# Local attention of a fused four-block kernel: masks added in VectorE's reduction, head squares summed in one VectorE instruction, q and k scaled in one GpSimd product

**Trace summary.** How to read it: one execution, slowest core, us unless ns; L and a number is a source line. 1 busy time by engine, 2 the same in 40 slices (tenths; PEclk the granted TensorE clock), 3 DMA queues, 4 the chain that set the end, 5 groups by cost and what they waited for, 6 DMA issues and landing times.

```text
span 996.7 us, 17642 instructions
## 1 busy us (share of the span) xinstructions
PE 822.9 (83%) x5004; PEld 530.4 (53%) x5004; DVE 755.4 (76%) x2830; ACT 600.3 (60%) x1515; POOL 486.2 (49%) x375
## 2 busy tenths in 40 slices
PE   5667778787787877767868999998986999999987
PEld 3524455555554545446625666666433766666633
DVE  1938899999999999722258999998236899999523
ACT  3665545455554555426576788777634777877652
POOL 4003677767777776853024555553034455555100
PEclk9677999999999999987998999999988999999989
DMA  6600000000000000000000000000000000000001
GB/s 216 186 0 0 1 2 1 0 1 0 0 0 0 0 0 0 1 1 0 1 0 1 1 0 0 0 0 1 0 1 0 2 0 0 0 0 1 1 1 42
DMA packets 17692, 11.55 MB, mean 12 GB/s; under 512 B 6083, under 2 KB 16749, under 8 KB 17517
## 3 DMA queue, kind: packets, MB, share of 16 engines
q1 hardware_dynamic: 15932, 11.02, 3.5%
q10 hardware_dynamic: 1712, 0.01, 0.1%
HBM read 9.98 MB, written 1.05 MB: 11 GB/s over the span
## 4 chain that ended last, share of the span: by engine, by line
PE 37%; DVE 25%; ACT 20%; issue 14%; POOL 1%; DVEq 1%; DMA 1%; SPq 0%; ACTq 0%; POOLq 0%
PE PS L915 26%; DVE arena L1497 12%; ACT arena L821 8%; PE PS L1195 4%; ACT arena L684 4%; PE PS L919 4%; DVE nmx L1623 3%; DVE arena L1591 2%; PE PS L1162 2%; DVE cand L1479 2%; ACT arena L834 1%; ACT rstd L577 1%; DVE PS L1483 1%; ACT rstd L580 1%; DVE arena L1593 1%
## 5 line engine op out<-in xcount | busy, mean ns | idle before, releaser
L684 ACT COPY arena<-PS 128x512 f32<-128x512 f32 x256 | 131.8, 599 | 143.3 <-PE PS L915 143.3
L438 POOL TENSOR_TENSOR arena<-arena 128x1024 f32<-128x1024 f32 x64 | 151.0, 2359 | 113.1 <-DVE arena L1497 113.1
L915 PE MATMUL PS<-ZA,ZB 64*128 64x512 f32 x512 | 132.9, 635 | 80.1 <-DVE arena L1497 54.6
L1497 DVE SCALAR_TENSOR_TENSOR arena<-PS,thr,arena 128x1024 f32<-128x1024 f32 x128 | 158.5, 1279 | 26.5 <-ACT arena L684 23.7
L821 ACT ACTIVATE arena<-PS,nmx 128x192 f32<-128x192 f32 x256 | 103.7, 431 | 35.0 <-DVE nmx L1623 35.0
L915 PEld LDWEIGHTS PS<-ZA,ZB 64*128 64x128 f32 x512 | 51.1, 192 | 121.4 <-issue 121.4
L495 POOL TENSOR_TENSOR arena<-arena 128x512 f32<-128x512 f32 x64 | 64.6, 1010 | 100.2 <-ACT arena L798 97.4
L501 POOL TENSOR_TENSOR arena<-arena,rr 128x512 f32<-128x512 f32 x32 | 52.4, 1638 | 87.7 <-ACT rr L811 87.7
L438 POOL TENSOR_TENSOR rotL<-arena 128x1024 f32<-128x1024 f32 x32 | 75.4, 2357 | 2.8
L915 PE MATMUL PS<-wqkv_s,hc 128*128 128x512 f32 (+1 forms) x160 | 67.7, 536 | 8.5 <-ACT arena L798 3.2
L1640 DVE TENSOR_SCALAR arena<-arena,rinv 128x192 f32<-128x192 f32 x256 | 68.0, 329 | 1.1
(11 more groups left out here) (205 smaller groups left out, 1938.8 us busy)
## 6 DMA issues: line engine op xcount, KB each, us to landing
rot_s<-in_rotary SPq DMA_DIRECT2D x1, 2048.0 KB
wqkv_s<-in_L_ffn_wqkv SPq DMA_DIRECT2D x1, 1536.0 KB
x_tok<-in_L_attn_x SPq DMA_DIRECT2D x4, 256.0 KB, 4.3
rotL<-in_L_ffn_wq SPq DMA_DIRECT2D x1, 1024.0 KB, 7.6
out<-x_tok SPq DMA_DIRECT2D x4, 256.0 KB, 2.3
wmod_s<-in_L_wmod SPq DMA_DIRECT2D x2, 384.0 KB, 5.5
w_s<-in_L_ffn_w SPq DMA_DIRECT2D x1, 682.0 KB
arena<-in_L_ffn_expert_down SPq DMA_DIRECT2D x1, 512.0 KB, 9.4
```

The costliest lines, as they stand in the source:

```text
L438: nc.gpsimd.tensor_tensor(out, a, b, ALU.add).then_inc(added_ready, 1)
L684: A.copy(head_s[2 * p + j][:, n * CH:(n + 1) * CH], bank(2 * j + n)).then_inc(pair_ready, 1)
L915: return nc.tensor.matmul(o, w, m, start=start, stop=stop)
L1497: V.scalar_tensor_tensor(out=head_s[h], in0=PS[:, 2 * j * CH:2 * (j + 1) * CH], scalar=thr[:, u, h:h + 1], in1=head_s[h], op0=ALU.is_ge, o ...
```

**Starting point.**

- median of 3 runs: 998.01 us (993.82 to 998.97)
- profiled execution: 998.5 us, span 996.7 us
- granted TensorE clock, mean: 0.948 of full speed
- TensorE matmul busy: 822.9 us, 83%
- VectorE busy: 755.4 us, 76%
- ScalarE busy: 600.3 us, 60%
- GpSimd busy: 486.2 us, 49%
- chain that ended last: PE 37%, DVE 25%, ACT 20%, issue 14%, POOL 1%

**Task.**

```python
h = shift_token(x)
q, k, v = jnp.split(h @ wqkv, 3, axis=-1)          # each to 8 heads of 64
q = l2norm(q) * qs                                  # t / clip(norm(t), 1e-12), per head
k = l2norm(k) * ksc
q, k = rotary_xpos(q, k)
# local_attention: windows of 64, each query window sees its own and the one before
bq = q.reshape(b, h, w, WINDOW, d) * QK_SCALE
sim = jnp.einsum('bhwid,bhwjd->bhwij', bq, bk)
mask = (i < j) | (i > j + WINDOW) | (j == -1)
sim = jnp.where(mask, -jnp.finfo(sim.dtype).max, sim)
attn = jax.nn.softmax(sim, axis=-1)
out = jnp.einsum('bhwij,bhwjd->bhwid', attn, bv)
x = x + out @ wo
```

**Patch.**

- The mask matmuls are gone, and the scores start their PSUM banks. Eight `tensor_tensor_reduce` on VectorE, one a head, add the mask, negate, write the result into the buffer of the probabilities in SBUF and keep the minimum; ScalarE's exponential of a head reads that buffer and waits for its own head alone.
- GpSimd's two halvings of the squares are gone; VectorE reduces all 64 squares of the 16 heads of q and k in one instruction.
- VectorE's product of q with 1/norm is gone; GpSimd's product now takes q and k together, and the transposes of both wait for it.
- Heads go in order 0 to 3 and 4 to 7 instead of even and odd, and the transposes of the probabilities are ordered by head pair.

```diff
+        def prob(h):
+            return pr[:, h // 2, (h % 2) * KEYS:(h % 2 + 1) * KEYS]
...
-                def halve_squares(t):
-
-                    pool.wait_ge(sq2_ready, t + (START + 1))
-                    v = sq2[:, :].rearrange("p (g d) -> p g d", d=DH)
-                    for i, n in enumerate((DH // 2, DH // 4)):
-                        if i:
-                            pool.wait_ge(half_ready, 2 * t + (START + 1))
-                        nc.gpsimd.tensor_tensor(v[:, :, 0:n], v[:, :, 0:n], v[:, :, n:2 * n], ALU.add).then_inc(half_ready, 1)
-
-                def scale_k(t):
+                def scale_qk(t):
+                    pool.wait_ge(ra_ready, t + (START + 1))
                     pool.wait_ge(ka_ready, t + (START + 1))
                     pool.wait_ge(r_ready, t + (START + 1))
-                    v = ra[:, INNER:2 * INNER].rearrange("p (g d) -> p g d", d=DH)
-                    nc.gpsimd.tensor_tensor(v, v, rr[:, H:2 * H].unsqueeze(2).to_broadcast([P, H, DH]),
+                    v = ra[:, :].rearrange("p (g d) -> p g d", d=DH)
+                    nc.gpsimd.tensor_tensor(v, v, rr[:, :].unsqueeze(2).to_broadcast([P, 2 * H, DH]),
                                             ALU.mult).then_inc(rotk_ready, 1)
...
-                def exps(t, j):
-
-                    act.wait_ge(max_ready, 2 * t + (START + j + 1))
-                    for h in range(j, H, 2):
-                        ins = A.activation(pr[:, h // 2, j * KEYS:(j + 1) * KEYS], scores_of(h), ACT.Exp,
-                                           bias=nmx[:, place(h):place(h) + 1], accum_out=rsum[:, place(h):place(h) + 1])
+                def exps(t, half):
+
+                    for h in range(4 * half, 4 * half + 4):
+                        act.wait_ge(max_ready, H * t + (START + h + 1))
+                        ins = A.activation(prob(h), prob(h), ACT.Exp, scale=-1.0,
+                                           bias=nmx[:, h:h + 1], accum_out=rsum[:, h:h + 1])
                     ins.then_inc(p_ready, 1)
...
-                    for j, (b, ready, done) in enumerate(((3, rotq_ready, qT_ps), (7, rotk_ready, qkT_ps))):
+                    for j, (b, ready, done) in enumerate(((3, rotk_ready, qT_ps), (7, rotk_ready, qkT_ps))):
...
-                def masks(t, m):
-
+                def scores(t, u):
                     pe.wait_ge(pT_ready, t + START)
                     pe.wait_ge(pTo_ready, t + START)
                     pe.wait_ge(pTw_ready, t + START)
-                    for j in range(2):
-                        if j:
-                            pe.wait_ge(qT_ready, t + (START + 1))
-                        for b in range(2 * j, 2 * j + 2):
-                            add(bank(b, 2 * KEYS).rearrange("p (e k) -> p e k", e=2), ident_bf[:, :],
-                                keys_of(m, j).unsqueeze(1).to_broadcast([P, 2, KEYS]), start=True)
...
-                        ins = add(scores_of(h), qT[rows, h // 2, :], keys_of(kT[rows, u, h // 2, :], j))
-                        if h >= H - 2:
+                        ins = add(scores_of(h), qT[rows, h // 2, :], keys_of(kT[rows, u, h // 2, :], j), start=(place(h) % 2 == 0))
+                        if h % 4 == 3:
                             ins.then_inc(sim2_ps, 1)
 
                 def turn_p(t):
 
-                    for j in range(3):
-                        if j < 2:
-                            pe.wait_ge(pn_ready, 2 * t + (START + j + 1))
-                        for g in range(H // 2):
-                            o = (0, TILE + 2 * WIN, TILE)[j]
-                            ins = nc.tensor.transpose(bank(j)[:, g * P:(g + 1) * P], pr[:, g, o:o + P], ident[:, :])
-                        ins.then_inc(pT_ps, 1)
+                    for half in range(2):
+                        pe.wait_ge(pn_ready, 2 * t + (START + half + 1))
+                        for g in range(2 * half, 2 * half + 2):
+                            for j in range(3):
+                                o = (0, TILE + 2 * WIN, TILE)[j]
+                                ins = nc.tensor.transpose(bank(j)[:, g * P:(g + 1) * P], pr[:, g, o:o + P], ident[:, :])
+                                if g == H // 2 - 1:
+                                    ins.then_inc(pT_ps, 1)
...
                 def sum_squares(t):
-                    dve.wait_ge(half_ready, 2 * t + (START + 2))
-                    V.tensor_reduce(ss[:, :], sq2[:, :].rearrange("p (g d) -> p g d", d=DH)[:, :, 0:DH // 4], AX_X,
+                    dve.wait_ge(sq2_ready, t + (START + 1))
+                    V.tensor_reduce(ss[:, :], sq2[:, :].rearrange("p (g d) -> p g d", d=DH), AX_X,
                                     ALU.add).then_inc(sssum_ready, 1)
-
-                def scale_q(t):
-                    dve.wait_ge(ra_ready, t + (START + 1))
-                    dve.wait_ge(r_ready, t + (START + 1))
-                    v = ra[:, 0:INNER].rearrange("p (g d) -> p g d", d=DH)
-                    V.tensor_tensor(v, v, rr[:, 0:H].unsqueeze(2).to_broadcast([P, H, DH]), ALU.mult).then_inc(rotq_ready, 1)
...
-                def maxima(t, j):
-                    dve.wait_ge(sim2_ps, 2 * t + (START + j + 1))
-                    s = PS[:, 2 * j * CH:(2 * j + 2) * CH].rearrange("p (b c) -> p b c", c=CH)[:, :, 0:2 * KEYS]
-                    V.tensor_reduce(nmx[:, 4 * j:4 * j + 4].rearrange("p (b e) -> p b e", e=2),
-                                    s.rearrange("p b (e k) -> p b e k", k=KEYS), AX_X, ALU.max,
-                                    negate=True).then_inc(max_ready, 1)
+                def maxima(t, half, m):
+                    dve.wait_ge(sim2_ps, 2 * t + (START + half + 1))
+                    plain(dve)
+                    for h in range(4 * half, 4 * half + 4):
+                        V.tensor_tensor_reduce(out=prob(h), in0=scores_of(h), in1=keys_of(m, h % 2), scale=-1.0,
+                                               scalar=-LOWEST, op0=ALU.add, op1=ALU.min,
+                                               accum_out=nmx[:, h:h + 1]).then_inc(max_ready, 1)
```

More of the change, by code:

```diff
@@ L194, in build @@
         hs_ready, hv_ready, q2_ps, qk2_ps, v2_ps, v2_ready, sq2_ready, ss_ready = count("hs_ready hv_ready q2_ps qk2_ps v2_ps v2_ready sq2_ready ss_ready")
-        lnss_ready, r_ready, rot0_ready, sqk_ready, rot1_ready, rotq_ready, rotk_ready = count("lnss_ready r_ready rot0_ready sqk_ready rot1_ready rotq_ready rotk_ready")
-        ra_ready, ka_ready, half_ready, sssum_ready, rinv_ready = count("ra_ready ka_ready half_ready sssum_ready rinv_ready")
+        lnss_ready, r_ready, rot0_ready, sqk_ready, rot1_ready, rotk_ready = count("lnss_ready r_ready rot0_ready sqk_ready rot1_ready rotk_ready")
+        ra_ready, ka_ready, sssum_ready, rinv_ready = count("ra_ready ka_ready sssum_ready rinv_ready")
         qT_ps, qkT_ps, qT_ready, kT_ready, sim2_ps, max_ready, p_ready = count("qT_ps qkT_ps qT_ready kT_ready sim2_ps max_ready p_ready")
@@ L525, in _ @@
                 base = NT * l
-                halve_squares(base)
                 add_k(base)
-                scale_k(base)
+                scale_qk(base)
                 keep_window(base, 0)
-                halve_squares(base + 1)
                 add_k(base + 1)
-                scale_k(base + 1)
+                scale_qk(base + 1)
                 keep_values(base, 0)
@@ L538, in attend @@
                     if left >= 2:
-                        halve_squares(t + 2)
                         add_k(t + 2)
-                        scale_k(t + 2)
+                        scale_qk(t + 2)
                     if left >= 1:
@@ L808, in inv_norms @@
                     act.wait_ge(lnss_ready, t + (START + 1))
-                    act.wait_ge(rotq_ready, t + START)
                     act.wait_ge(rotk_ready, t + START)
@@ L1169, in masks @@
                     pe.wait_ge(pTw_ready, t + START)
-                    for j in range(2):
-                        if j:
-                            pe.wait_ge(qT_ready, t + (START + 1))
-                        for b in range(2 * j, 2 * j + 2):
-                            add(bank(b, 2 * KEYS).rearrange("p (e k) -> p e k", e=2), ident_bf[:, :],
-                                keys_of(m, j).unsqueeze(1).to_broadcast([P, 2, KEYS]), start=True)
-                def scores(t, u):
                     pe.wait_ge(qT_ready, t + (START + 1))
@@ L1230, in _ @@
                 turn_qk(base)
-                masks(base, mask0_bf)
                 scores(base, 0)
@@ L1250, in attend @@
                         turn_qk(t + 1)
-                        masks(t + 1, mask_bf)
                         scores(t + 1, 1 - u)
@@ L1630, in copy_pT, with inverses, normalise @@
                     V.tensor_copy(pT[:, H // 2:H, :], bank(1).rearrange("p (a b) -> p a b", b=TILE)).then_inc(pTo_ready, 1)
[L1632 to L1640, removed]
+                def inverses(t, half):
+                    dve.wait_ge(p_ready, 2 * t + (START + half + 1))
```

(17 more changed lines are left out.)

**After the run.** The kernel now needs 5.1% more time.

The changed kernel takes 1046.84 us (median; 1044.53 to 1048.64), the kernel before 996.94 us in the same comparison (993.82 to 998.97): a ratio of 1.0508, 95% interval 1.0484 to 1.0532, or 49.9 us more. The forecast was 1055 us, range 1028 to 1085.

A forecast was written before the change was run, and what follows sets the result against it. The attention loop's chain of waits, with VectorE hardly ever idle, was taken as the bound: pieces of 3.45, 3.77 and 5.6 us make a 12.8 us turn, 1.9 more, some 57 us over 32 tiles; 1055 us, range 1028 to 1085.

The forecast's parts named there:

- The product of 1024 columns takes 3.4 us: Start of scaling to transposes: GpSimd's wider product estimated at 3.4 us, q's transposes wait for it; 3.45 us, 2.1 more.
- From the transposes to the maxima: Second piece of the loop, with copy of q and rotation between: stays 3.77 us, as mask matmuls ran beside other waits.
- From the maxima to the next scaling: Third piece of the loop: 5.80 us before, 5.6 us after, summed from VectorE's work and 0.9 us.
- 0.9 us for guard, reciprocal, Ln and Exp: Term of the third piece, maxima to next scaling: 0.9 us added to VectorE's reductions and add.
- the eight adding reductions: VectorE's maxima with masks, third piece: 0.35 us for each 192 columns, 2.8 us for eight.
- the sum over 1024 squares: VectorE's reduction in the third piece: 1.2 us instead of 0.4.
- the add of q's parts: VectorE's add in the third piece: 1.655 us before, beside GpSimd's add of k, which now runs earlier; 0.7 expected.
- A turn of 12.8 us, 57 us in all: Whole attention loop: each turn 1.9 us longer; over 32 tiles, less at a layer's ends, some 57 us.
- VectorE's saved product of q: Attention loop: the 0.7 us VectorE saves on its product with q is lost in its wait for the transposes.
- The way to the other side: GpSimd's 1024 columns in 2.4 us, reductions 0.25 each: turn 10.8, 993 us; over 0.5% faster has chance 0.04, within 0.5% 0.04.

**Why the size came out, and which steps did not.**

**The main cause.** GpSimd's product of q and k starts just as VectorE begins its last four normalising products, and the two engines do not run these at the same time: the four take 2.83 us instead of 1.01, the transposes of the probabilities wait for them, and behind those the transposes of q and k. Over the whole run the normalising products take 117.3 us instead of 68.0. With the very same products written in a form that also puts out its sums, they ran alongside GpSimd, one every 0.33 us, and the kernel fell from 1046.8 to 1016.9 us. So 30 of the 50 us are this exclusion, and rather more than fewer, since that form costs VectorE 0.10 us more for each of eight products.

The page "SBUF — State Buffer" of the Trainium skill, section "Who interferes with whom", says that `tensor_scalar` can run in a mode that takes the port pair which VectorE shares with GpSimd, that the form which also writes out its accumulator cannot, and that whichever engine issues first keeps the pair for its whole instruction. The traces agree on the first two: 2.83 us for the four beside GpSimd, against one every 0.33 us in the other form. They show that one engine waits for the other's whole instruction, but the starts of the rows do not tell which: in the kernel before, GpSimd's product of k took 1.69 us, against 1.04 us with nothing in front of it, so it waited for VectorE's product of q, although its row begins 0.10 us earlier. With that product of VectorE taken out of the same kernel, GpSimd's wide product took 1.91 us, no more than the 1.90 it takes elsewhere.

**How the 50 us divide.** Put in one after the other, the parts gave 1006.1 us (masks with the maxima), 1016.9 us (and all squares summed by VectorE) and 1046.8 us (and q scaled by GpSimd), from 995 to 997 us: about 10, 11 and 30 us in this order. The first two shares hold collisions too: there GpSimd's product of k alone held up the last normalising products by 0.85 and 0.92 us a turn.

**Step by step.** A turn is one tile of the attention loop, 10.92 us before the change.

- *The product of 1024 columns takes 3.4 us, and q's transposes start 3.45 us behind its start instead of 1.35.* The 3.38 us measured are close; the reason is wrong. The product takes 1.90 us. Doubling k's 1.69 us doubled a wait as well: 0.65 us of it was GpSimd standing behind VectorE's product of q. The remaining 1.5 us are the rest of the held-up normalising products (0.7 us) and the second half of the probabilities' transposes (0.7 us), with hand-overs. This is the step that failed; two errors, a duration that was too long and a collision that was not seen, made up for each other. Scaling q in a GpSimd instruction of its own, so that its transposes wait for less, was worth only 7 us (1039.8 against 1046.8), where the width alone would have been worth some 30.
- *From the transposes to the maxima nothing changes, 3.77 us.* Right: 3.82.
- *From the maxima to the next scaling 5.6 us instead of 5.80, as a sum of VectorE's work and 0.9 us for guard, reciprocal, Ln and Exp.* Right in size, 5.49 us, but not by this sum. Its rows for VectorE held or were too large: the eight adding reductions came every 0.28 us, 2.2 us in all where 2.8 were reckoned, the sum over 1024 squares took 1.21 us (1.2 reckoned), the add of q's parts 0.69 us (0.7 reckoned, 1.655 before). From the end of the sum of squares to the next scaling it took 1.54 us and not 0.9. The two misses cancel, and the same sum for the kernel before (1.81, 1.66, 0.41 and 0.9) gives 4.8 us where 5.80 were measured. In both kernels it is ScalarE that sets this piece. After the change the guarded squares were ready 0.6 us before ScalarE came to Ln, behind its eight exponentials and two copies. The piece got shorter because ScalarE's first exponential now waits for its own head alone and starts 0.39 us behind the start of VectorE's maxima; before it waited for the maxima of four heads and started 0.99 us behind.
- *A turn of 12.8 us, 57 us in all.* The turn is 12.69 us. 26 tiles run at full turn; 26 times 1.77 is 46 us, and the starts of the layers bring the other 3 to 4. To reckon with 32 tiles was a little too much.
- *VectorE's saved product of q is lost in its wait for the transposes.* About right in size: the product took 0.60 us of a turn, and VectorE now waits 0.66 us a turn for TensorE. It waits for the transposes of the probabilities, though, not for those of q, and the larger loss was not foreseen: 1.83 us a turn in which its normalising products stand still.
- *The way to the other side: GpSimd does 1024 columns in 2.4 us and the reductions come every 0.25 us, which makes a turn of 10.8 us and 993 us in all.* By the prediction's own terms this is 11.0 us (2.45, 3.77 and 4.8), or about 1000 us. The product was even quicker, 1.90 us, and the reductions came nearly so, every 0.28 us, and the turn was still 12.69. What separated the two was the collision, which neither case had in it.

With only the scaling of q moved to GpSimd in the old kernel (1021.2 us) the wide product starts 0.85 us into the last four normalising products, when the fourth is already under way: the four take 1.01 us, and there q's transposes do wait for the wide product, 0.56 us a turn. The same edit costs 25 us for one reason there and 30 us for another on top of the other two parts, where the product starts 0.21 us into the four, 0.6 us earlier.

**What to carry to other kernels.**

Before work is moved between VectorE and GpSimd, look in the timeline at what the other engine does in that stretch: a product from SBUF to SBUF on one can stop the other for its whole length, and the engine whose rows look long may be the one that waited. Take an operation's duration from a row with nothing beside it; 1.69 us was 1.04 us of work. If a collision can't be moved, another form of the instruction may avoid it, here at 0.10 us for each and 30 us gained, which still left the kernel 2% slower than before the change.

**What the runs showed of the hardware.**

- GpSimd's product with a factor broadcast over 64 columns took 1.04 us for 512 columns and 1.90 us for 1024, against 2.36 us for its add of two full operands of 1024 columns (1.27 us for 512).
- VectorE's reduction with an added mask (a PSUM and an SBUF operand, 192 columns) came every 0.28 us, with an accumulator read of 0.08 us behind each that overlaps the next; it kept that pace beside GpSimd's add of k.
- VectorE's normalising product over 192 columns comes every 0.23 us (four in 1.01 us, one alone 0.32 us); in the form that writes out sums, every 0.33 us.
- VectorE's add of two SBUF operands of 512 columns took 0.69 us with nothing beside it, and 1.67 us when GpSimd's add had begun 0.15 us before it.
